# A gated cross-attention and mixture-of-experts kernel: first weight scales from column norms, finer tile groups, and new engine orders ahead of the experts

### Which function is being tuned?

```python
# x: (4, 512, 512), ctx_2048: (4, 512, 512), Wg: (512, 8), w1: (8, 512, 2048), w2: (8, 2048, 512), all f32
def _L0_xattn_ref(x, weight):
    xq = quant_dequant_act_1x128(x)            # per row, blocks of 128, to fp8 and back
    wq = quant_dequant_weight_128x128(weight)  # per 128x128 block
    return jnp.einsum('emk,enk->emn', xq, wq)
def _moe_forward(x, Wg, w1, w2):               # S = 2048 rows, 8 experts, top 2, C = 640 rows an expert at most
    probs = jax.nn.softmax(xr @ Wg, axis=-1)
    gate_vals, expert_idx = jax.lax.top_k(probs, K)
    ...                                        # pos: rank of a row in its expert's list; kept = pos < C
    h = jax.nn.relu(jnp.einsum('ecd,edf->ecf', dispatched, w1))
    expert_out = jnp.einsum('ecf,efd->ecd', h, w2)
    ...
x = x + jnp.tanh(g_xattn[0]) * _L0_xattn_ref(_layernorm(x, axis=-1), ctx_2048)
x = x + jnp.tanh(g_ffn[0]) * _L0_ffn_ref(_layernorm(x, axis=-1), L0_ffn_Wg, L0_ffn_w1, L0_ffn_w2)
```

### What does the change do?

- The first expert's scales no longer come from the largest absolute value (reductions on VectorE, then an all-reduce on GpSimd). ScalarE squares each quarter of w1 and w2 with a sum per partition and quarter, a TensorE product with ones adds over the partitions, VectorE adds the four sums, ScalarE takes the root, and VectorE makes a power of two of it (`square`, `sums`, `first_norm`, `norm_root`, `first_scale`). The other experts keep their peaks.
- Routing goes in groups of 8, 4, 3 and 1 tiles, and the second normalisation in groups of 4, 4, 4, 3 and 1. The gates (`gates`) are a part of their own, and the row maximum is taken earlier in `choose`.
- The first low part of w1 is made ahead of the last batch's residuals, and the other three after the list.
- The order of calls up to the experts is written anew on TensorE, ScalarE, VectorE and GpSimd. `keep_busy` is defined and not called. The experts' loop is the same but for the counts that its waits compare with.

The core of the diff; the orders are cut to their later parts:

```diff
 SNAP = 2.0 ** 20 * (1.0 + 2.0 ** -6)
 SNAP_MIN = 1.5 * 2.0 ** 14 * (1.0 + 2.0 ** -6)
 JC = KD * MT
-GROUPS = ((0, 2), (2, 3), (3, 4))
+GROUPS = ((0, 8), (8, 12), (12, 15), (15, 16))
 W_TOP = 32.0
...
+            def sums(j):
+                pe.wait_ge(q["squared"], (j + 1) * KD)
+                if j == 1:
+                    pe.wait_ge(q["prod_read"], NT - 2)
+                pe.matmul(sums_ps[j], ones32, squares[:, j, :], start=True, stop=True).then_inc(q["summed"], 1)
...
             attend(3, [3])
-            router(1)
-            turn_norm(2)
-            router(2)
+            turn_norm(2, [3])
             place(0)
-            turn_norm(3)
+            router(2, [0])
+            router(2, [1])
+            router(2, [2])
+            router(2, [3])
+            turn_norm(3, [0])
+            turn_norm(3, [1])
+            turn_norm(3, [2])
+            turn_norm(3, [3])
+            router(3, [0])
             place(1)
-            router(3)
-            pe.wait_ge(q["prod_read"], B * MT)
+            router(3, [1])
+            router(3, [2])
+            router(3, [3])
+            place(2)
             find_group(0)
             find_group(1)
-            place(2)
+            place(3)
             find_group(2)
-            for s in range(NS):
-                turn_slots(s, xT_banks[s % 2])
+            find_group(3)
+            turn_slots(0, xT_banks[0])
+            turn_slots(1, xT_banks[1])
+            turn_slots(2, xT_banks[0])
+            turn_slots(3, xT_banks[1])
+            turn_slots(4, xT_banks[0])
             PASSES = ((0, 0), (0, 1), (1, 0))
...
+            def square(j, k):
+                act.wait_ge((w1_in, w2_in)[j][k], 16)
+                need(act, q["squared"], j * KD + k)
+                data = (w1_stage[:, k, :], w2_stage[:, WF * k:WF * (k + 1), :].rearrange("p f d -> p (f d)"))[j]
+                nc.scalar.activation(unread, data, ACT.Square, accum_out=squares[:, j, k:k + 1]).then_inc(q["squared"], 1)
...
+            def norm_root(j):
+                act.wait_ge(q["norm_in"], j + 1)
+                nc.scalar.activation(norms[:, j:j + 1], norms[:, j:j + 1], ACT.Sqrt).then_inc(q["norm_out"], 1)
+            def root(g):
+                tiles = slice(*NORMS[g])
+                act.wait_ge(q["var2"], g + 1)
+                nc.scalar.activation(std_b[:, tiles], var_eps2[:, tiles], ACT.Sqrt).then_inc(q["std2_ready"], 1)
...
+            row_mag(1, 0)
+            copy_turned(0, [1])
+            gain()
+            copy_turned(0, [2])
+            row_mag(1, 1)
+            context_mag(1)
+            copy_turned(0, [3])
+            centre(2)
+            down(1, [0])
+            down(1, [1])
+            square(0, 0)
+            square(0, 1)
+            up(2, 0)
+            up(2, 1)
+            copy_turned(1, [0])
+            down(1, [2])
+            down(1, [3])
+            row_mag(2, 0)
+            row_mag(2, 1)
+            copy_turned(1, [1])
+            square(0, 2)
+            centre(3)
+            root(0)
+            square(0, 3)
...
+            split_w1(0, 0)
+            copy_turned(3, [2])
+            normalise(2, [0])
+            normalise(2, [1])
+            normalise(2, [2])
+            copy_norm(1, [3])
+            square(1, 3)
...
+            halve(2, 0)
+            copy_norm(2, [2])
+            halve(2, 1)
+            copy_turned(3, [3])
+            norm_root(1)
+            root(3)
+            copy_norm(2, [3])
+            root(4)
+            exponents(0)
+            normalise(3, [0])
+            normalise(3, [1])
+            normalise(3, [2])
+            normalise(3, [3])
+            keep_logits(1)
+            copy_norm(3, [0])
+            halve(3, 0)
+            copy_norm(3, [1])
+            halve(3, 1)
+            exponents(1)
+            copy_norm(3, [2])
+            split_w1(0, 1)
+            copy_norm(3, [3])
+            keep_logits(2)
+            keep_logits(3)
+            exponents(2)
+            exponents(3)
+            split_w1(0, 2)
+            first_columns(0)
+            split_w1(0, 3)
+            first_columns(1)
+            first_columns(2)
+            first_columns(3)
+            first_columns(4)
...
-            def norm_var(b):
-                for m in range(MT):
-                    last = V.bn_aggr(mv2[:, m, :], bn2[:, b % 2, m, :])
+            def norm_var(g):
+                i0, i1 = NORMS[g]
+                for i in range(i0, i1):
+                    last = V.bn_aggr(mv2[:, i, :], bn2[:, i // MT % 2, i % MT, :])
                 prep.step(last)
-                V.tensor_scalar(var_eps2[:, :], mv2[:, :, 1], EPS, None, ALU.add).then_inc(q["var2"], 1)
-            def norm_scale(b):
-                dve.wait_ge(q["std2_ready"], b + 1)
-                need(dve, q["xn_ready"], b * MT)
-                refine(prep, var_eps2[:, :], std_b[:, :], std2_b[:, :], rstd_b[:, :])
-                V.scalar_tensor_tensor(shift[:, :], mv2[:, :, 0], -1.0, rstd_b[:, :], ALU.mult,
+                V.tensor_scalar(var_eps2[:, i0:i1], mv2[:, i0:i1, 1], EPS, None, ALU.add).then_inc(q["var2"], 1)
+            def norm_scale(g):
+                tiles = slice(*NORMS[g])
+                dve.wait_ge(q["std2_ready"], g + 1)
+                refine(prep, var_eps2[:, tiles], std_b[:, tiles], std2_b[:, tiles], rstd_b[:, tiles])
+                V.scalar_tensor_tensor(shift[:, tiles], mv2[:, tiles, 0], -1.0, rstd_b[:, tiles], ALU.mult,
...
+            def first_norm(j):
+                dve.wait_ge(q["summed"], j + 1)
+                V.tensor_reduce(norms[:, j:j + 1], sums_ps[j], X, ALU.add).then_inc(q["sums_read"], 1)
+                dve.wait_ge(q["sums_read"], j + 1)
+                alone(dve, q["norm_in"])
+            def first_scale(j):
+                dve.wait_ge(q["norm_out"], j + 1)
+                u = unit[:, j:j + 1]
+                prep.step(V.tensor_scalar(u, norms[:, j:j + 1], W_LEAST, None, ALU.max))
+                prep.step(V.tensor_scalar(u.bitcast(I32), u.bitcast(I32), EXPONENT, None, ALU.bitwise_and))
+                V.tensor_scalar(w_unscale[:, j:j + 1], u, 1.0 / NORM_TOP, None, ALU.mult)
+                prep.step(V.reciprocal(w_scale[:, j:j + 1], u))
+                V.tensor_scalar(w_scale[:, j:j + 1], w_scale[:, j:j + 1], NORM_TOP, None,
+                                ALU.mult).then_inc(q[f"scale{j + 1}_ready"], 1)
+                dve.wait_ge(q[f"scale{j + 1}_ready"], 1)
...
-            def first_peaks(j, ks):
-                for k in ks:
-                    if j == 1:
-                        last = peak_w2(0, k)
-                    else:
-                        for i in range(NF // KD * k, NF // KD * (k + 1)):
-                            last = peak_w1(0, i)
...
             def choose(g):
-                i0, i1 = GROUPS[g][0] * MT, GROUPS[g][1] * MT
+                i0, i1 = GROUPS[g]
                 n, tiles = i1 - i0, slice(i0, i1)
-                dve.wait_ge(q["logits_read"], GROUPS[g][1])
+                dve.wait_ge(q["logits_read"], g + 1)
                 logit, row = logits[:, tiles, :], row_a[:, tiles]
                 mine, other = over(logit, E), logit.unsqueeze(2).broadcast_to([P, n, E, E])
                 V.tensor_tensor(above[:, tiles], other, mine, ALU.is_gt)
                 prep.step(V.tensor_tensor(equal[:, tiles], other, mine, ALU.is_equal))
+                V.tensor_reduce(row, logit, X, ALU.max)
                 prep.step(V.tensor_tensor(equal[:, tiles], equal[:, tiles],
                                           lower_e[:, :, :].unsqueeze(1).broadcast_to([P, n, E, E]), ALU.mult))
+                V.tensor_tensor(prob[:, tiles, :], logit, over(row, E), ALU.subtract).then_inc(q["exp_in"], 1)
                 prep.step(V.tensor_tensor(above[:, tiles], above[:, tiles], equal[:, tiles], ALU.add))
                 prep.step(V.tensor_reduce(chosen[:, tiles, :], above[:, tiles], X, ALU.add))
                 V.tensor_scalar(chosen16[:, tiles, :], chosen[:, tiles, :], 2.0, None,
                                 ALU.is_lt).then_inc(q["chosen_ready"], 1)
                 prep.step(V.tensor_scalar(chosen[:, tiles, :], chosen[:, tiles, :], 2.0, None, ALU.is_lt))
-                prep.step(V.tensor_reduce(row, logit, X, ALU.max))
-                V.tensor_tensor(prob[:, tiles, :], logit, over(row, E), ALU.subtract).then_inc(q["exp_in"], 1)
-            def route(g):
-                i0, i1 = GROUPS[g][0] * MT, GROUPS[g][1] * MT
-                tiles = slice(i0, i1)
+            def gates(g):
+                tiles = slice(*GROUPS[g])
                 row = row_a[:, tiles]
                 dve.wait_ge(q["exp_out"], g + 1)
                 prep.step(V.tensor_reduce(row, prob[:, tiles, :], X, ALU.add))
                 prep.step(V.reciprocal(row, row))
                 prep.step(V.tensor_tensor(prob[:, tiles, :], prob[:, tiles, :], over(row, E), ALU.mult))
+            def route(g):
+                i1 = GROUPS[g][1]
```

(171 more changed lines are left out.)

340 lines of the change are left out of this document (145 added, 195 removed).

### What did one profiled run look like?

One profiled execution on the slowest core, in us unless ns is written; L12 is line 12 of the kernel. 1 busy time (PEld: TensorE's weight loads), 2 busy tenths in 40 slices (PEclk: granted clock), 3 DMA queues, 4 the chain that ended last, 5 costly groups with the idle time before them and its releaser, 6 DMA issues.

```text
span 935.7 us, 13282 instructions
## 1 busy us (share of the span) xinstructions
PE 840.5 (90%) x4733; PEld 406.2 (43%) x4734; DVE 682.8 (73%) x1155; ACT 354.6 (38%) x573; POOL 199.2 (21%) x167
## 2 busy tenths in 40 slices
PE   0477779739999999999999999999999999999997
PEld 0233346624444444444444444444444444444443
DVE  6999998787848788688868586858684868494530
ACT  4665685444422444143434143414341334133410
POOL 2322332050022203302320222022202220222001
PEclk9988779559999999999999999999999999999999
DMA  8600704226375438634762736273627362712000
GB/s 298 241 0 1 269 0 180 92 85 253 94 165 186 131 97 172 220 127 132 182 208 92 157 109 200 106 157 115 210 90 155 120 209 90 157 34 68 1 24 22
DMA packets 76698, 122.79 MB, mean 131 GB/s; under 512 B 40815, under 2 KB 40831, under 8 KB 72577
## 3 DMA queue, kind: packets, MB, share of 16 engines
q1 hardware_dynamic: 66976, 93.07, 31.8%
q0 software_dynamic: 9696, 29.39, 11.2%
HBM read 96.49 MB, written 18.87 MB: 123 GB/s over the span
## 4 chain that ended last, share of the span: by engine, by line
PE 81%; DVE 12%; issue 2%; ACT 2%; DMA 2%; POOL 1%; SPq 0%; DVEq 0%; ACTq 0%; POOLq 0%
PE mm L703 36%; PE mm L636 36%; PE mm L615 2%; DVE region L1036 2%; PE marks_ps L520 2%; PE mm L676 1%; PE mm L479 1%; PE xT_ps L499 1%; DVE region L1032 1%; DMA w_stage<-in_ctx 1%; DVE region L1011 1%; DVE region L1000 1%; POOL region L407 1%; DVE bn L1056 1%; DVE region L1052 1%
## 5 line engine op out<-in xcount | busy, mean ns | idle before, releaser
L703 PE MATMUL mm<-region,w_split 128*128 128x512 f16 x1536 | 348.1, 380 | 0.0
L636 PE MATMUL mm<-region 128*128 128x512 f16 x1536 | 335.8, 379 | 0.5 <-issue 0.5
L636 PEld LDWEIGHTS mm<-region 128*128 128x128 f16 x1536 | 148.2, 98 | 180.0 <-issue 4.6
L703 PEld LDWEIGHTS mm<-region,w_split 128*128 128x128 f16 x1536 | 142.4, 98 | 158.2 <-issue 2.7
L919 ACT ACTIVATE region<-mm 128x512 f16<-128x512 f32 x128 | 76.4, 597 | 321.1 <-PE mm L703 317.6
L1297 DVE SCALAR_TENSOR_TENSOR region<-mm,region 128x512 f16<-128x512 f32 x128 | 88.5, 692 | 84.3 <-ACT region L919 80.6
L420 POOL DMA_INDIRECT out<-region,back_now x40 | 64.9, 1623 | 168.5 <-DVE region L1310 141.4
L1300 DVE SCALAR_TENSOR_TENSOR region<-w_stage,w_scale,region 128x512 f16<-128x512 f32 x128 | 96.5, 754 | 0.0
L922 ACT ACTIVATE region<-w_stage,w_scale 128x512 f16<-128x512 f32 x128 | 91.1, 712 | 0.0
L1102 DVE TENSOR_REDUCE top<-w_stage 128x1 f32<-128x512 f32 x128 | 85.8, 678 | 0.0
L397 POOL PARTITION_ALL_REDUCE peak_all<-peak x16 | 5.9, 371 | 365.0 <-DVE peak L1082 358.5
(11 more groups left out here) (169 smaller groups left out, 643.5 us busy)
## 6 DMA issues: line engine op xcount, KB each, us to landing
w_stage<-in_L_ffn_w SPq DMA_DIRECT2D x64, 1024.0 KB, 5.5
region<-in_x SPq DMA_DIRECT2D x4, 1024.0 KB, 13.8
x_split<-region SPq DMA_DIRECT2D x8, 512.0 KB, 3.4
out<-region SPq DMA_DIRECT2D x4, 1024.0 KB, 6.3
w_stage<-in_ctx SPq DMA_DIRECT2D x2, 1024.0 KB, 13.2
region<-in_ctx SPq DMA_DIRECT2D x2, 1024.0 KB, 15.8
region<-x_split,row_next POOLq DMA_INDIRECT x40, 8.3
region<-out,row_next POOLq DMA_INDIRECT x40, 4.6
```

What stands on the lines that cost most here:

```text
L636: mm = pe.matmul(mm2[s % 2][:, :], hidden[:, hh, f, s * P:(s + 1) * P], w2_split[:, wh, f, :], start=(f == 0 and hh + wh == 0), stop=(f == ...
L703: mm = pe.matmul(products(f), w1_split[:, wh, k, f * P:(f + 1) * P], xT[:, xh * KD + k, 0:WIDE], start=(k == 0 and wh + xh == 0), stop=(k ...
```

### How long did it take before?

| | |
|---|---|
| median of 3 runs | 937.92 us (937.86 to 941.93) |
| profiled execution, its own time / span | 937.51 us / 935.7 us |
| TensorE busy | 840.5 us (90%) |
| VectorE busy | 682.8 us (73%) |
| ScalarE busy | 354.6 us (38%) |
| GpSimd busy | 199.2 us (21%) |
| first choice of experts (two batches), VectorE | 160.5 to 164.5 us |
| first expert's list read | 191.5 us |
| GpSimd's first gather of rows | 193.6 us |
| first product of the first expert | 208.0 us |
| ScalarE activation over 128x2048 f32 (w1's high part), mean of one | 1990 ns |

### What did the forecast say?

Before the first expert product at 208.0 us, dependent work on VectorE, TensorE and ScalarE bounds the kernel; afterwards a nearly full TensorE, untouched. Savings of 10, 5 and 2 us gave 937.9 - 17 = 921 us, range 911 to 931 us.

### What happened to the run time?

The kernel now needs 2.7% less time.

The changed kernel takes 912.91 us (median, 912.49 to 914.79) against 937.89 us for the kernel before in the same runs. The ratio is 0.9733, 95% interval 0.9718 to 0.9747, so 25.0 us less. The predicted 921 us was 8 us too high and the range of 911 to 931 us holds the time.

A forecast was written before the change was run, and what follows sets the result against it.

The forecast's parts named there:

- smaller norm groups: Second normalisation ahead of the first expert: smaller groups were estimated to save 2 us.
- The peaks, 10 of 12 us on the path: Ahead of the list: dropping w1 and w2 peaks saves VectorE a net 12 us, 10 us of it counted.
- VectorE's 68.1 busy of 72 us: Between 60 and 132 us: this busy time was taken to show that VectorE sets the pace.
- TensorE's work drawn forward: TensorE, idle 22 us before 132 us, then full to 160 us, could start some work earlier if VectorE delivers earlier.
- The routing's tail, 5 us: Routing, 160 to 193 us: one-hots leave, first choice comes earlier, extra groups cost about 4 us; net gain 5 us.
- The way to a slower kernel: Ahead of the experts: ScalarE's squares delay TensorE, extra groups add 4 us, about 942 us; slower by over 0.5%: chance 0.04.

The follow-up runs named there:

- the plain copies: Transposing DMAs of experts 2 to 8's gathered rows replaced by same-size plain copies; on the kernel before 938.12 us against 937.57 us, ratio 1.0002.
- the base: The kernel before with only the transposing DMAs of experts 2 to 8 made plain copies of the same size: 938.12 us, ratio 1.0002.

### Why was the prediction right, and which part of it was not?

The prediction had the side and the place right, and the time inside its range. It counted 17 us, 10 for the peaks taken off VectorE, 5 in the routing and 2 from smaller norm groups, and 25.0 us were measured. Its mechanism was right in part only, and the term that turned out largest had no number in it.

**The main cause.** The larger part of the gain, about 16 us, comes from the new orders and groups, with the peaks still on VectorE: the new kernel with the peaks put back took 921.82 us against 937.57 us before. The change of scales gives the other 8.9 us (921.82 to 912.91 us). The new orders bring TensorE's work forward. Between 60 and 132 us TensorE does 252 entries in place of 148, 64.8 us busy in place of 50.2 us, at a mean granted clock of 0.94 in place of 0.82, and the last entry of the last batch's attention begins at 139.6 us and not at 153.5 us. With the peaks put back it does 255 entries there, so this is the work of the order and not of the squares. In the old order TensorE waits 13.5 us in this stretch for rows that ScalarE scales, and ScalarE 16.1 us for VectorE's rounding of them; what is not done by 132 us then stands on the chain, which is TensorE to 158.6 us and mostly TensorE from 165.8 to 179.6 us. Issuing the second batch's router products twice there, a group of 3.9 us that grew to 10.4 us, put the list 4.9 us later and made the kernel 6.6 us slower.

Part of the gain may be clock. The same work ahead of the first expert took TensorE 125.3 us busy before (549 entries, mean granted clock 0.80), 115.7 us after (553 entries, 0.86) and 113.9 us in the new order with the peaks (549 entries, 0.85). How much of these 10 to 11 us reached the end was not measured, and which engine's order, or which of the finer groups, gives how much of the 16 us was not tried apart.

**The peaks, 10 of 12 us on the path.** The size was near, 8.9 us, but by luck, since the reason given for it was wrong. The prediction took VectorE's 68.1 busy of 72 us up to 132 us as the sign that VectorE's relief arrives. Yet 11.9 of the 14.3 us of reductions lay behind 132 us, beside a nearly full TensorE, and the rest ahead of a wait for ScalarE and GpSimd. Leaving the peaks out of the old order, with nothing in their place, gave 3.9 us only. They pay in the new order because VectorE is then on the chain where they stand: with the peaks back in it, 11.9 us of reductions lay on the chain between 113 and 146 us, and TensorE was busy only 19.4 of 28 us from 132 to 160 us (27.1 before). The step that failed is the reading of a stretch's busy share for a part of the change that mostly acts in the next stretch.

**TensorE's work drawn forward.** The prediction saw that TensorE was idle 22 us before 132 us and full after it, and gave it no term of its own; it only let it pass VectorE's saving on. That is the missing term. With the peaks still in place the new order alone starts the last residual at 146.4 us and not at 156.6 us. The old order with the peaks left out and VectorE's order changed in four places, about 22 us less VectorE work ahead of the list, gained 6.4 us: the last residual came 7.3 us earlier, the list only 4.6 us. So VectorE's relief alone does not empty TensorE's backlog.

**VectorE beside GpSimd.** The prediction took VectorE's busy time as work. 19.5 us of it up to the last residual was, as the pairs of instructions are read, standing still beside GpSimd's products, seen as instructions of 1.22 us that took 4.51 us; in the new kernel it is 10.6 us. Changing only VectorE's order in four places of the old kernel, so that reductions, statistics and residuals meet those products, gave 3.9 us. How much of the new order's 16 us is of this kind was not measured apart.

**The routing's tail, 5 us.** From the last residual to the list it became 5.2 us shorter (34.9 to 29.6 us), the size predicted, but not by the small last group. With the last batch routed as one group the new kernel took 911.06 us, about 2 us less and not more. Nor is the size firm: with the plain copies the kernel before took 36.9 us for this part, 2 us more than without them. What the trace shows in its place is a smaller backlog: 18.3 us of TensorE work between the last residual and the list where there were 24.2 us. That this is the cause was argued from the traces, not tried apart from the order. The 2 us for smaller norm groups were not tested.

**The way to a slower kernel.** The squares did fill ScalarE (68.2 of 72 us between 60 and 132 us) and it is nearly all of the chain from 36 to 90 us. Against the peaks in the same order they still won 8.9 us. What they cost by themselves was not tried.

### What carries over to other kernels?

A busy share shows which engine is full in a stretch, not which one sets the end; before pricing work that leaves an engine, look where each instance of it stands on the chain, and what the other engines still have to do when that engine is done. Work that is cheap in one order can be on the path in another, so a change that reorders everything and removes something is priced as two, the order first. And when an instruction of one shape has two durations, look at what runs beside it: its longer form is a wait that another order can fill with instructions that are not held up.

### What was not expected of the hardware?

- A VectorE operation over 16x16 elements took 3.48 us while GpSimd multiplied 128x2048 elements in 3.61 us, and VectorE's rounding of 1024 columns took 4.51 us in place of 1.22 us. The holding up goes both ways: GpSimd's product took 4.52 us where it met a VectorE instruction that had begun before it. Row statistics over four tiles (2.46 us), reductions over 2048 columns (2.29 us) and residuals that read PSUM (0.75 us) did not change.
- More TensorE work did not keep the clock up. In the kernel with the second batch's router products doubled, 64 entries back to back took 10.4 us, where 32 took 3.9 us, and the last batch's router products took 6.81 us as in the base. The clock fell inside the doubled group, with TensorE busy throughout: 1.00 from 153 to 155 us, 0.80 to 158 us, and then 0.50, the lower of its two levels (1.2 GHz). From 165 us in the kernel before and from 145 us in the kernel after it stays at 0.50 until the first expert's products.
